# Two recurrent transformer layers on one core: the first layer's combination in halves shared with GpSimd, and three of 16 batches dense through the second layer's experts

### What is the reference?

```python
def _L0_ffn_ref(x, ...):                    # 8 experts, top 2
    ...                                     # out = 0.5*gelu(shared) + sum of weighted experts
    out = (out - mean) * rsqrt(var + LN_EPS) * gamma + beta
    return out

def _L1_attn_ref(x, norm_weight, w_qkv, temperature, w_out):
    xn = x * rsqrt(mean(x * x) + EPS) * norm_weight
    ...                                     # attention over channels, 8 heads

def _L1_ffn_ref(x, rW1, rb1, rW2, rb2, We1, be1, We2, be2):   # 4 experts, top 2
    rh = gelu(x @ rW1 + rb1)
    router_probs = softmax(rh @ rW2 + rb2)
    expert_weights, expert_indices = top_k(router_probs, 2)
    one_hot = jax.nn.one_hot(expert_indices, E)
    token_mask = one_hot.sum(axis=2)
    combine_w = (one_hot * expert_weights[..., None]).sum(axis=2)
    out = zeros_like(x)
    for e in range(E):
        xi = x * token_mask[..., e:e + 1]
        h = gelu(xi @ We1[e] + be1[e])
        out = out + (h @ We2[e] + be2[e]) * combine_w[..., e:e + 1]
    return out

x = x + s0 * silu(_L0_ffn_ref(xn)); xn = layernorm(x)
x = x + s1 * silu(_L1_ffn_ref(xn))
```

### Which lines change?

- The first layer's combination goes by halves: statistics of row tiles 0 to 15 are finished before those of 16 to 31, GpSimd does the sum of choices for quarters 2 and 3, gamma and beta for quarters 1 to 3, and gate and residual for quarters 2 and 3. ScalarE normalises all four quarters. The statistics use fewer small operations, and the RMS norm's part moves behind the dense tiles, ahead of the second attention.
- The second layer's transposes and router go by halves too, ScalarE copies the transposed rows instead of VectorE, and the router's logits leave PSUM in two operations instead of 16.
- Batches 0 to 2 (row tiles 0 to 5) aren't routed in the second layer: each goes through all four experts, 12 dense tiles of 256 rows, straight from the transposed rows in SBUF, and VectorE adds the weighted results. TensorE does tiles 0, 1 and the first half of 2 before the counting matmuls of the routing, and the rest before the second attention. GpSimd scatters 52 times instead of 64.
- The second layer has 29 routed tiles instead of 36. Its first weights and rows are loaded without waiting for the end of the attention.

```diff
+ND = 3
+TD = ND * S // P
+NDJ = ND * E1
...
+def tiles_for(experts, tokens):
+    return (tokens * TOPK - experts) // TS + experts
...
+NJ0, NJ1 = -(-tiles_for(E0, TOK) // NWB) * NWB, tiles_for(E1, TOK - TD * P)
+FIRST = (0, TD)
+DENSE = (0, NDJ)
...
@@ sync
-                sp.wait_ge((A0, A1)[l]["s"], NB + 1)
+                    sp.wait_ge(A0["s"], NB + 1)
...
+                if l == 0:
+                    for e in range(E1):
+                        sp.dma_start(wb[e], wcat1[e * P:(e + 1) * P, :]).then_inc(moe[1][f"W{e}"], 16)
@@ gpsimd
-                    for t in range(T):
+                    for t in range(FIRST[l], T):
                         scatter_rows(l, k, t)
...
             store_outputs(0, NJ0)
+            for q in range(2, 4):
+                add_choices(q)
+            for q in range(1, 4):
+                gamma_beta(q)
+            pool.wait_ge(s_x2, 16)
+            pool.wait_ge(A0["s"], NB + 1)
+            for q in range(2, 4):
+                add_gated(q)
             route_and_scatter(1)
@@ tensor
-                    staged([(transposes, 1), (router_hidden, 2), (router_logits, 3)])
+                    for h in range(2):
+                        staged([(transposes, 1), (router_hidden, 2), (router_logits, 3)], h * NB // 2, (h + 1) * NB // 2)
...
+                if nj == 0:
+                    pe.wait_ge(pre[1]["lg"], KEPT_LOGITS[1])
+                    for j in range(NDJ):
+                        up(j, j % NWB, 0, xTd[j // E1])
+                        if j:
+                            down(j - 1, (j - 1) % NWB, dense=True)
+                        if j == 2:
+                            route_pe(1, E1, bank[0], bank[1])
+                    down(NDJ - 1, (NDJ - 1) % NWB, dense=True)
+                    return
...
             pre_pe(1)
-            route_pe(1, E1, bank[0], bank[1])
+            experts(1, 0)
+            pe.wait_ge(rou[1]["kept"], 1)
...
@@ scalar
-            experts(0, NJ0)
             act.wait_ge(pre[0]["shb"], 4)
             A(sh_sb, sh_sb, ACT.Gelu).then_inc(pre[0]["shg"], 1)
...
+            experts(0, NJ0)
+            normalise_gate(0)
+            normalise_gate(1)
+            act.wait_ge(com[0]["z"], 1)
+            silu(0, 0)
+            act.wait_ge(com[0]["sum"], 3)
+            silu(0, 1)
+            for q in range(2, 4):
+                normalise_gate(q)
+            for q in range(2, 4):
+                act.wait_ge(com[0]["sum"], q + 2)
+                silu(0, q)
             pre_act(1)
             route_act(1, E1)
+            experts(1, 0)
@@ vector
+                def weigh_outputs(j, v):
+                    u, b, e = v % 2, j // E1, j % E1
+                    dve.wait_ge(m["down"], j + 3)
...
+                    V.tensor_tensor(yb[u], bank[6 + u][:, 0:2 * D].rearrange("p (s d) -> p s d", s=2),
+                                    mid(wb[v][:, WROW - D:WROW], 2), ALU.add).then_inc(m["yb"], 1)
...
+                    for s_ in range(2):
+                        t = b * 2 + s_
+                        weight = cw[:, t * E1 + e:t * E1 + e + 1]
+                        if e:
+                            last = V.scalar_tensor_tensor(yy[:, 0, t, :], yb[u][:, s_, :], weight, yy[:, 0, t, :], ALU.mult,
+                                                          ALU.add)
+                        else:
+                            last = V.tensor_scalar(yy[:, 0, t, :], yb[u][:, s_, :], weight, None, ALU.mult)
...
+            experts(0, NJ0)
+            dve.wait_ge(pre[0]["shg"], 1)
+            for q in range(2):
+                st.link(add_choices(0, q))
+                add_shared(q)
+            gate_stats(0)
+            dve.wait_ge(com[0]["sum"], 1)
+            add_shared(2)
+            z = yy[:, 0, 0:8, :]
+            dve.wait_ge(com[0]["normed"], 1)
+            st.link(V.tensor_tensor(z, z, mid(gamma_bc[:, :], 8), ALU.mult))
+            V.tensor_tensor(z, z, mid(beta_bc[:, :], 8), ALU.add).then_inc(com[0]["z"], 1)
+            dve.wait_ge(com[0]["sum"], 2)
+            add_shared(3)
+            gate_stats(1)
+            dve.wait_ge(s_x2, 16)
+            for q in range(2):
+                add_gated(q)
+            finish_stats(None, 0, T // 2)
+            pre_dve(1, E1, 0)
+            for q in range(2, 4):
+                dve.wait_ge(com[0]["x1"], q - 1)
+                take_stats(lambda t: xres[:, t, :], q)
+            finish_stats(None, T // 2, T)
+            pre_dve(1, E1, 1)
+            router_logits(0)
+            router_logits(1)
             route_shift(1)
...
             route_rows(1)
+            st.sync()
+            experts(1, 0)
...
+            st.link(V.tensor_tensor(tmpa[:, :], rstd[:, :], rstd[:, :], ALU.mult))
+            st.link(V.tensor_tensor(tmpa[:, :], tmpa[:, :], var[:, :], ALU.mult))
+            st.link(V.tensor_scalar(var[:, :], tmpa[:, :], 1.0 / D, RMS_EPS, ALU.mult, ALU.add))
+            rsqrt(rrms[:, :], var[:, :], tmpa[:, :], tmpb[:, :])
```

More of the change, by code:

```diff
@@ L23 @@
 NOWHERE = 1e6
[L26 to L33, removed]
+ND = 3
[6 more added lines that the diff above has]
+DENSE = (0, NDJ)
 NSLOT = max(NJ0, NJ1) * TS
+EMPTIES = [-(-nj * TS // (P * 4)) for nj in (NJ0, NJ1)]
 WROW = HID + HC * D + HC + D
@@ L84, in leave, with staged @@
         self.base, self.k, self.it = self.base + turns * self.per, 0, None
-def staged(stages):
-    for i in range(NB + max(lag for _, lag in stages)):
+def staged(stages, lo=0, hi=NB):
+    for i in range(lo, hi + max(lag for _, lag in stages)):
         for stage, lag in stages:
-            if 0 <= i - lag < NB:
+            if lo <= i - lag < hi:
                 stage(i - lag, (i - lag) % 2, (i - lag) // 2)
@@ L122, in build @@
     stk_dram = nc.dram_tensor("stk_dram", [2, NB * D, TERMS, S], bf16, kind="Internal").ap()
-    xg_dram = [nc.dram_tensor(f"xg_dram{l}", [(NJ0, NJ1)[l] * TS, XW], fp32, kind="Internal").ap() for l in range(2)]
+    xg_dram = [nc.dram_tensor(f"xg_dram{l}", [EMPTIES[l] * P * EROWS, XW], fp32, kind="Internal").ap() for l in range(2)]
     yg_dram = [nc.dram_tensor(f"yg_dram{l}", [TOPK * TOK + (NJ0, NJ1)[l] * TS, D], fp32, kind="Internal").ap() for l in range(2)]
@@ L238, in build @@
         yw = [take(2) for _ in range(NWB)]
-        take = carve()
+        xTd = [biasA[:, :, :].rearrange("p h b -> p (h b)").bitcast(fp32)[:, b * S:(b + 1) * S] for b in range(ND)]
+        take = carve(biasT[:, :, :].rearrange("p h b -> p (h b)"), H0 * BW)
         cc = [take(D) for _ in range(2)]
@@ L298, in build @@
         NW = 6
-        NEMPTY = [nj * TS // (P * EROWS) for nj in (NJ0, NJ1)]
+        NEMPTY = EMPTIES
         @block.sync
@@ L536, in attend_pool, with add_choices, gamma_beta, add_gated @@
                 assert sent == TOPK * T
+            def add_choices(q):
+                y0, y1 = (yy[:, k, q * 8:q * 8 + 8, :] for k in range(TOPK))
+                pool.wait_ge(com[0][f"g{q}"], 16 * TOPK)
+                g.tensor_tensor(y0, y0, y1, ALU.add).then_inc(com[0]["sum"], 1)
+            def gamma_beta(q):
+                z = yy[:, 0, q * 8:q * 8 + 8, :]
+                pool.wait_ge(com[0]["normed"], q + 1)
+                st.link(g.tensor_tensor(z, z, mid(gamma_bc[:, :], 8), ALU.mult))
+                g.tensor_tensor(z, z, mid(beta_bc[:, :], 8), ALU.add).then_inc(com[0]["sum"], 1)
+            def add_gated(q):
+                z, r_, s_ = (b_[:, q * 8:q * 8 + 8, :] for b_ in (yy[:, 0], xres, s_sb))
+                pool.wait_ge(com[0]["silu"], q + 1)
+                st.link(g.tensor_tensor(z, z, s_, ALU.mult))
+                g.tensor_tensor(r_, r_, z, ALU.add).then_inc(com[0]["x1"], 1)
             def store_outputs(l, nj):
                 m = moe[l]
+                def store(j, v):
+                    u = v % 2
+                    outputs = j + (DENSE[l] + 5) if isinstance(j, int) else pool.to_reg(j + (DENSE[l] + 5))
+                    pool.wait_ge(m["ids"], 3 + v)
+                    pool.wait_ge(m["y"], outputs)
+                    for s_ in range(2):
+                        g.indirect_dma_start(
+                            out=yg_dram[l], out_offset=bass.IndirectOffsetOnAxis(ap=yid[v][:, s_:s_ + 1].bitcast(u32), axis=0),
+                            in_=yb[u][:, s_, :], in_offset=None).then_inc(m[f"stored{u}"], 16)
                 with pool.Fori(0, nj // NWB) as it:
                     for v in range(NWB):
[L543 to L550, removed]
+                        store(it * NWB + v, v)
+                for j in range(nj // NWB * NWB, nj):
+                    store(j, j % NWB)
             for u in range(2):
@@ L772, in transposes, with up, down @@
                     tr(XT[u][:, P:2 * P], xg[u][:, 1, 0:D], ident[:, :]).then_inc(m["T"], 1)
-                def up(j, v, fourth):
+                def up(j, v, fourth, rows=None):
                     u = v % 2
-                    pe.wait_ge(m[f"W{v}"], fourth * 16 + 16)
-                    pe.wait_ge(m["xT"], j + 3)
```

(76 more changed lines are left out.)

175 lines of the change are left out of this document (86 added, 89 removed).

### Where does the old version spend its time?

One profiled execution on the slowest core, in us unless ns is written; L12 is line 12 of the kernel. 1 busy time (PEld: TensorE's weight loads), 2 busy tenths in 40 slices (PEclk: granted clock), 3 DMA queues, 4 the chain that ended last, 5 costly groups with the idle time before them and its releaser, 6 DMA issues.

```text
span 986.4 us, 17913 instructions
## 1 busy us (share of the span) xinstructions
PE 734.5 (74%) x5456; PEld 500.6 (51%) x5456; DVE 584.3 (59%) x1342; ACT 476.8 (48%) x892; POOL 470.7 (48%) x420
## 2 busy tenths in 40 slices
PE   0746878799999999859999992008688619999940
PEld 0533133334333333328999992007576518999940
DVE  6647888877887678612444343995578503434425
ACT  0533465577777677734455552323314404545521
POOL 7800444478788678612555542000067743554530
PEclk9977788889998789868999997558887959999975
DMA  6578541112122112176777775200011136777747
GB/s 193 180 204 254 191 145 46 34 48 71 53 70 63 58 52 70 62 256 199 225 231 234 222 233 142 50 0 1 1 41 50 53 121 176 235 221 237 227 132 190
DMA packets 124280, 129.99 MB, mean 132 GB/s; under 512 B 11936, under 2 KB 104016, under 8 KB 124240
## 3 DMA queue, kind: packets, MB, share of 16 engines
q1 hardware_dynamic: 115280, 111.00, 38.8%
q0 software_dynamic: 8960, 18.50, 5.3%
HBM read 86.00 MB, written 43.33 MB: 131 GB/s over the span
## 4 chain that ended last, share of the span: by engine, by line
PE 57%; DVE 16%; POOL 6%; issue 6%; ACT 5%; DMA 4%; SPq 4%; ACTq 0%; POOLq 0%; DVEq 0%
PE wide L780 14%; PE wide L791 14%; POOL xg_dram L503 6%; PE wide L690 6%; PE wide L645 5%; PE wide L676 4%; PE wide L701 3%; PE wide L651 3%; ACT work L970 2%; SPq L338 2%; DVE stats L1126 2%; DVE work L1323 2%; PE wide L601 2%; DVE yy L1332 1%; DMA yy<-yg_dram 1%
## 5 line engine op out<-in xcount | busy, mean ns | idle before, releaser
L548 POOL DMA_INDIRECT yg_dram<-work x152 | 145.5, 957 | 181.3 <-DVE work L1419 155.3
L1323 DVE TENSOR_REDUCE work<-wide 128x4 bf16<-128x1024 f32 x128 | 156.5, 1227 | 55.9 <-PE wide L651 55.8
L1036 ACT ACTIVATE work<-wide,work 128x256 f32<-128x256 f32 x304 | 125.6, 471 | 116.8 <-PE wide L780 115.2
L780 PE MATMUL wide<-xT,work 128*128 128x256 f32 x608 | 151.4, 394 | 5.7 <-DMA work<-in_wcat 4.6
L791 PE MATMUL wide<-work 128*128 128x128 f32 x1216 | 147.9, 275 | 0.0
L791 PEld LDWEIGHTS wide<-work 128*128 128x128 f32 x1216 | 141.9, 192 | 0.1
L780 PEld LDWEIGHTS wide<-xT,work 128*128 128x128 f32 x608 | 114.1, 198 | 20.5 <-DMA work<-in_wcat 5.4
L511 POOL TENSOR_TENSOR work<-work,biasT 128x1024 f32<-128x1024 f32 x32 | 75.8, 2370 | 93.9 <-ACT work L970 93.4
L1404 DVE COPY xT<-wide 128x256 f32<-128x256 f32 x76 | 32.2, 424 | 127.8 <-PE wide L772 127.8
L511 POOL TENSOR_TENSOR yy<-yy,biasT 128x1024 f32<-128x1024 f32 x32 | 75.6, 2364 | 49.1 <-ACT yy L970 49.1
L645 PE MATMUL wide<-biasA,turnb 128*128 128x512 bf16 x256 | 87.1, 426 | 6.0 <-DVE wide L1314 5.0
(11 more groups left out here) (235 smaller groups left out, 1275.6 us busy)
## 6 DMA issues: line engine op xcount, KB each, us to landing
work<-in_wcat SPq DMA_DIRECT2D x76, 578.0 KB
work<-stk_dram SPq DMA_DIRECT2D x128, 96.0 KB
xg_dram<-empty SPq DMA_DIRECT2D x38, 260.0 KB, 3.3
work<-xg_dram SPq DMA_DIRECT2D x76, 130.0 KB
yy<-yg_dram SPq DMA_DIRECT2D x16, 512.0 KB, 7.2
stk_dram<-yy SPq DMA_DIRECT2D x32, 192.0 KB, 2.1
stk_dram<-yy SPq DMA_DIRECT2D x32, 128.0 KB, 2.1
biasT<-ext_dram SPq DMA_DIRECT2D x1, 3072.0 KB, 11.8
```

The lines of the kernel that those rows point to most:

```text
L548: g.indirect_dma_start(out=yg_dram[l], out_offset=bass.IndirectOffsetOnAxis(ap=yid[v][:, s_:s_ + 1].bitcast(u32), axis=0), in_=yb[u][:, s_ ...
L780: last = mm(HP[u][c // 2][:, (c % 2) * TS:(c % 2 + 1) * TS], wb[v][:, c * P:(c + 1) * P], xT[u][:, :], start=True, stop=True)
L1036: A(hb[u][:, c, :], bank[2 + 2 * u + c // 2][:, (c % 2) * TS:(c % 2 + 1) * TS], ACT.Gelu, bias=wb[v][:, bc:bc + 1]).then_inc(m["gelu"], 1)
L1323: V.tensor_reduce(nmax[:, :, 2 * t:2 * t + 2].rearrange("p c e -> p e c"), wide[t % 2][:, :].rearrange("p (e c k) -> p e c k", e=2, c=2), ...
```

### What were the times without the change?

| | us |
|---|---|
| median of 3 runs (993.4 to 997.89) | 993.63 |
| the profiled execution, its own time | 988.28 |
| its span in the trace | 986.4 |
| first layer's experts end on TensorE | 599 |
| combination of the first layer: from, to | 611.3, 669.5 |
| in it: VectorE's sums and statistics; statistics' small operations; ScalarE's pass; the rest up to the last statistics; small operations of both norms | 16.4; 5.1; 9.4; 18.8; 8.5 |
| second layer's transposes and router (16 batches), from, to | 670.1, 704.2 |
| second attention on TensorE: from, to | 719.5, 781.5 |
| second layer's routed tiles: first and last matmul | 809.7, 949.0 |
| granted clock of TensorE, mean of the span | 0.853 |

### What did the forecast say?

The prediction took the kernel as a chain of stages, each bound by another engine, the scatter setting the pace behind routing. Terms -19 + 2.5 + 10 - 26 - 2 - 0.5 = -35 gave 958 us, 947 to 970 in 8 of 10 cases.

### Faster or slower?

New time over old: 0.984, so faster.

The changed kernel takes 976.18 us (median of 5 runs, 974.79 to 998.97) against 993.40 us before, taken beside it: the ratio is 0.984, 95% interval 0.981 to 0.988. Some executions of a program run over 1.5% longer than its fastest, at a lower granted clock (998.97 is one), and every ratio here leaves them out. It is faster by about 1.6%, 16 to 17 us, where 35 us were forecast.

A forecast was written before the change was run, and what follows sets the result against it.

The forecast's parts named there:

- the combination would save 19 us: First layer's combination to router logits: halves and GpSimd's help have logits ready near 685 instead of 704 us, minus 19.
- the strongest way to the other side: GpSimd and VectorE slow each other in the combination and dense tiles take twice their time: ends near 1010 us; slower 0.02.
- a second mishap: Dense tiles, tied to VectorE's weighing, run at twice their time between routing and attention, giving back 33 us.
- the first mishap: GpSimd and VectorE slow each other in the combination so nothing is won there, giving back 19 us.
- The limit changes sides behind the routing: Routing to first routed matmul: scatter shrinks from 85 to about 69 us, TensorE's work sets the pace, 90.6 becomes 101, plus 10.
- Seven routed tiles fewer: Second layer's routed tiles: seven fewer give 26 us back, a warm clock and preloaded weights 2 more.
- a dense tile ahead of the attention is paid in full once the idle 25 us are filled: Between routing and second attention: TensorE owes some 33 us of dense tiles, twelve of 3.52 with three and a half done earlier.
- The counting matmuls behind the dense tiles: Second layer's routing: counting matmuls queue behind two and a half dense tiles, which outlast VectorE's approach, plus 2.5 us.
- The tail: After the last expert matmul: nearly unchanged, no gain forecast.

The follow-up runs named there:

- second profile: The changed kernel itself, unaltered, run again beside the kernel with GpSimd's operations cut to an eighth: 979.17 us, ratio 0.985 to before.

### Why was the prediction wrong?

The kernel became 16 to 17 us faster (976.18 us), where 958 us were forecast with a range of 947 to 970. The direction was right, the gain half of what was said. The forecast was a sum of stages, and one step of it failed.

**The step that failed: the combination would save 19 us, it saved nothing.** The forecast had the first half of the rows normalised 36 us after the first addition, with GpSimd's help, and its sum had no term for what the two engines do to each other. In the changed kernel it took 56.4 us, and the router's logits were ready 93.2 us after the first addition against 92.9 before. **The main cause of the missing 20 us is that VectorE and GpSimd stop each other: 12 VectorE instructions stood still for 20.1 us in all while one of GpSimd's 2.3 us operations ran,** among them ten on 16 values a lane that need 0.17 us and took up to 2.36. With GpSimd's operations cut to an eighth of their rows, and VectorE's instructions and every wait left as they were, the stretch took 37.1 us, 1 more than the forecast's 36, and the kernel 956.7 us, near the forecast's 958 and 22.5 us less than the changed kernel taken beside it. With GpSimd's whole share given to VectorE, 14 us of work more on the busier engine, the stretch took 45.5 us and the kernel 966.3 us. With GpSimd's last four operations merely started later it took 47.9 us. And with the combination of before put into the changed kernel, VectorE alone in one pass but with the shorter statistics, it took 55.8 us. Against the 58.8 us before the change the shorter statistics thus gave 3.0 us, and the halves with GpSimd's share took 0.6 of that back.

The Trainium skill, page "SBUF — State Buffer", section "Who interferes with whom", has a rule for this: the two engines share a port pair under an exclusive lock, a VectorE instruction with two SBUF inputs contends for it with a GpSimd instruction that reads SBUF, one in a two-port mode contends with GpSimd too, and one with at most one SBUF input outside these modes does not. Of the two-port mode it says that whoever issues first has the pair for the whole instruction and the other "fully blocks". The trace agrees: TENSOR_TENSOR and TENSOR_SCALAR were held (2.36 and 2.20 us instead of 0.17), the statistics with their one input were not (1.64 us for eight either way).

The mechanism had been named in the prediction, as the strongest way to the other side, and priced right: nothing won in the combination. But it stood there only together with a second mishap, dense tiles at twice their time, which did not come; slower as a whole had a chance of 2 in 100, and the range did not reach the time that the first mishap gives alone, 958 plus 19, 977 us. A rival whose price is the largest term of the sum belongs in the range by itself.

**The steps that held.**
- The limit changes sides behind the routing. Before, TensorE waited 25.4 us for scattered rows; after, half a microsecond. From the routing's end to the first routed tile 101.6 us went by, 101 were forecast. The sum agrees more closely than its terms, and that is partly luck: the rest of the dense tiles took 34.4 us where the forecast had 33 (its own figures, eight and a half tiles at 3.52 us, give only 30), the RMS norm's part 4.8 where it had 4, the attention and the start of the experts 62.4 where it had 65.
- Seven routed tiles fewer, with weights and rows already there and a warm TensorE: 30.2 us less, 28 forecast.
- That a dense tile ahead of the attention is paid in full once the idle 25 us are filled. With two dense batches instead of three the kernel took 965.7 us, its second attention began 25.3 instead of 39.2 us behind the routing, and the routed tiles, two more, took 7.5 us longer. That run also says that the third dense batch was a loss here.

**Small terms that were off.** The counting matmuls behind the dense tiles cost the routing 3.8 us instead of 2.5. TensorE's granted clock was 0.58 of full speed, near its lower level of 1.2 GHz, over the 7 us in which the first two dense up-projections ran: they took 6.51 us together, where two at full clock take 3.5. With the combination of before put back the clock stayed at 1.00 there, the two took 3.72 us, and the stage 16.5 us instead of 18.6, so about 2 us of the 3.8 go with the clock. In all kernels with the router in halves the two took 5.4 to 6.7 us; why is open. The tail became 2.4 us shorter, where none was forecast: between the last matmul and the first addition of the second layer 20.6 us went by instead of 22.7. There were rows of 26 row tiles left to load instead of 32, and most of the difference (1.7 us) lies between the last stored results and the start of the last load.

**What stays open.** In both profiles of the changed kernel the first layer's experts ended 15.3 and 16.5 us later than before, with a granted clock of 0.84 between 200 and 400 us where the kernel before had 0.92. Five other kernels, each the changed one with an edit behind that point, ended them 2 to 8 us later than before, with 0.87 to 0.90. So it goes with the clock and not with the code alone; what sets the clock was not found.

### What carries over to other kernels?

Before giving GpSimd a share of VectorE's elementwise work, ask what VectorE runs beside it: a chain of tiny dependent operations is the worst neighbour, since each one can be held for a whole GpSimd operation. Put GpSimd's long operations where VectorE waits anyway or does what isn't held, or cut them short; here starting four of them later gave 8.5 us of the stretch back, and giving GpSimd nothing gave 10.9. And where a sum has one term that a known rival could wipe out, let the range reach it.

### What did the runs show of the hardware?

- When GpSimd's operations follow one another, VectorE gets the held instruction and at most one more through between two of them, then is held again: in the changed kernel five small operations, at 668.61, 670.93, 673.39, 675.44 and 677.82 us, took 2.20, 2.21, 2.02, 2.26 and 2.15 us while GpSimd ran five of 2.2 to 2.4 us, with a single one of 0.16 to 0.17 us or none let by in between. A dependent chain thus moved at GpSimd's pace.
- Busy time hides it. VectorE was busy 53.6 of the 56 us from 626 to 682 us, and 20 us of that were standing still. What shows it is a duration far above that of the same form elsewhere, which ends with an instruction of the other engine.
- TensorE's granted clock fell close to its lower level for some microseconds although TensorE had been busy just before, 6.79 of 7 us. The stretches around the first dense tiles of the changed kernel, columns: stretch, length, busy us (instructions) of PE, PEld, DVE, ACT, POOL, granted clock, DMA share, GB/s.

```profile
712.00:719.00 7.00, 6.79 (x47) 6.31 (x45) 0.03 (x1) 4.57 (x9) 0.00 (x0) 0.94 0.00 0
719.00:726.00 7.00, 6.75 (x20) 5.51 (x21) 5.97 (x22) 4.20 (x9) 0.00 (x0) 0.58 0.00 0
```

- Over the first attention the granted clock differs between stretches of one execution and between executions, and the time goes with it. The same view of the kernel before:

```profile
250.00:300.00 50.00, 46.82 (x449) 19.10 (x447) 41.09 (x41) 38.97 (x55) 41.43 (x28) 0.96 0.22 66
300.00:350.00 50.00, 48.58 (x409) 17.48 (x409) 34.69 (x36) 33.05 (x47) 36.24 (x26) 0.80 0.18 55
350.00:400.00 50.00, 47.11 (x450) 19.59 (x452) 41.16 (x41) 38.09 (x55) 41.73 (x27) 0.95 0.20 60
```

And of the changed kernel, in its second profile:

```profile
250.00:300.00 50.00, 48.58 (x416) 17.46 (x404) 35.32 (x36) 34.19 (x49) 35.59 (x24) 0.81 0.17 51
350.00:400.00 50.00, 48.58 (x410) 19.01 (x410) 35.15 (x37) 32.56 (x46) 36.44 (x25) 0.80 0.20 58
```

At 0.96 and 0.95 of full speed GpSimd was busy 41 to 42 of 50 us, at 0.81 and 0.80 some 36, in either kernel: the other engines got less work in the same time.
